# Transposed inputs, a folded LayerNorm and fp16 code transposes in a fused attention and FFN kernel

## The edit

The host hands over x, the context and all weights also in transposed layout, and x in its own layout as well. The query projection multiplies the raw transposed x by a weight whose column means have been taken out (one matmul with ones and one VectorE instruction), and the reciprocal standard deviation is applied when the result leaves PSUM. The integer codes of the FFN get a larger constant added, so that their low fp16 half can be transposed as fp16, and ScalarE turns it back to the integer on the way out. The transposes of the weights, of x and of the context are gone. Rounding of the FFN weights moves from GpSimd to ScalarE, clipping from VectorE to GpSimd, and small scalings of the FFN from VectorE to GpSimd. The schedule begins one slot later in its numbering (slot -1), every sequence is projected in the slot just ahead of its scores, and the FFN weights are requested by the ScalarE queue after the first copy of q.

```diff
+CODE = 16896.0
...
+STEP, ZERO = 512.0, -1536.0
...
+        def codes(words):
+            return words.bitcast(F16)[:, 0::2]
...
-        SLOTS = range(-2, B + 4)
...
+        SLOTS = range(-1, B + 4)
+        A_AT, B_AT = {}, {}
         for t in SLOTS:
-            for kind, b in (("m", t - 1), ("at", t - 3), ("o", t - 3), ("n", t - 2)):
+            for i, kind, b in ((0, "proj", t + 1), (3, "xq", t - 4), (4, "kt", t + 1), (6, "qt", t + 1)):
                 if 0 <= b < B:
-                    b_use[kind, b] = len(b_use)
-        A_AT = {(-2, 1): ("xc", 0), (-2, 3): ("proj", 0), (-1, 3): ("qt", 0),
-                (0, 1): ("xc", 2), (0, 3): ("proj", 2), (0, 5): ("qt", 1)}
-        B_AT = {(-2, 5): ("xc", 1), (-1, 1): ("kt", 0), (-1, 4): ("proj", 1), (0, 2): ("kt", 1)}
-        for t in range(1, B):
-            A_AT.update({(t, i): (kind, f) for i, kind, f in
-                         ((1, "xc", t + 2), (3, "proj", t + 2), (4, "kt", t + 1), (6, "qt", t + 1)) if f < B})
+                    A_AT[t, i] = (kind, b)
+            for i, kind, b in ((0, "m", t - 1), (2, "at", t - 3), (5, "o", t - 3), (7, "n", t - 2)):
+                if 0 <= b < B:
+                    B_AT[t, i] = (kind, b)
...
+        W_ROUND = {(t, i): n for n, (t, i) in enumerate(((2, 3), (2, 7), (3, 3), (3, 7), (4, 3), (4, 7)))}
+        W_CLIP = {(t, i): n for n, (t, i) in enumerate(((2, 5), (3, 1), (3, 5), (4, 1), (4, 5), (5, 1)))}
+        ABS_STEP = {(0, 5): 0, (0, 7): 1, (1, 1): 2}
...
-        TR_STEP = {(B - 1, 1): 0, (B - 1, 2): 1, (B - 1, 4): 2, (B - 1, 5): 3, (B, 1): 4, (B, 2): 5}
...
-            sp.dma_start(wg_raw[:, :].rearrange("p (o h) -> p o h", h=H), wg.rearrange("(o p) h -> p o h", p=P)).then_inc(in_ffn[0], 16)
-            sp.dma_start(wu_raw[:, :].rearrange("p (o h) -> p o h", h=H), wu.rearrange("(o p) h -> p o h", p=P)).then_inc(in_ffn[1], 16)
-            sp.dma_start(wd_raw[:, :].rearrange("p (o h) -> p o h", h=I), wd.rearrange("(o p) h -> p o h", p=P)).then_inc(in_ffn[2], 16)
-            sp.dma_start(lnw_bc[:, :], lnw.partition_broadcast(P)).then_inc(in_lnw, 16)
...
+                if (t, i) == (-1, 6):
+                    act.dma_start(wg_raw[:, :], wgT_in).then_inc(in_ffn[0], 16)
+                    act.dma_start(wu_raw[:, :], wuT_in).then_inc(in_ffn[1], 16)
+                    act.dma_start(wd_raw[:, :], wdT_in).then_inc(in_ffn[2], 16)
+                    act.dma_start(lnw_bc[:, :], lnw.partition_broadcast(P)).then_inc(in_lnw, 16)
...
+            act.dma_start(wq_in[:, :, :], wqT_in).then_inc(in_wq, 16)
+            act.dma_start(wkvT[:, :, :], wkvT_in).then_inc(in_wkv, 16)
+            act.dma_start(CT[:, 0, :, :], cT[:, 0, :, :]).then_inc(in_ct0, 16)
...
-            def round_w(n):
-                if n == 0:
-                    pool.wait_ge(wsc_ready, 1)
-                k = n // (NWP // 3)
-                g.tensor_scalar(wpart(n), wpart(n), wscale[:, k:k + 1], ROUND, ALU.mult, ALU.add).then_inc(w_round, 1)
-            def ternary_w(n):
...
+            def clip_w(n):
+                pool.wait_ge(w_round, n + 1)
+                g.tensor_scalar(wraw(n), wraw(n), ROUND - 1.0, ROUND + 1.0, ALU.max, ALU.min).then_inc(w_clip, 1)
                 pool.wait_ge(w_clip, n + 1)
-                g.tensor_scalar(wpart(n, True), wpart(n), 1.0, -ROUND, ALU.mult, ALU.add).then_inc(w_quant, 1)
+                g.tensor_scalar(wquant(n), wraw(n), 1.0, -ROUND, ALU.mult, ALU.add).then_inc(w_quant, 1)
...
+            def round_w(n):
+                act.wait_ge(wsc_ready, 1)
+                a.activation(wraw(n), wraw(n), ACT.Copy, scale=wscale[:, n // 2:n // 2 + 1], bias=ROUND).then_inc(w_round, 1)
...
-            def evac_xc(f):
-                bank, full, free, uses = front("xc", f)
-                act.wait_ge(full, uses + 1)
-                a.activation(xcT[:, :, :].rearrange("p a b -> p (a b)"), bank[:, :], ACT.Copy).then_inc(free, 1)
...
-            def evac_wT(n):
-                act.wait_ge(t_full, 2 * n + 1)
-                dst = (wgT[:, 0, :], wuT[:, 0, :], wdT[:, 0:IB // 2, :].rearrange("p a b -> p (a b)"))[n]
-                a.activation(dst, ps_a[:, :].bitcast(BF16), ACT.Copy).then_inc(t_act, 1)
...
-            def half_max(b):
-                pool.wait_ge(max_read, 8 * b + 8)
-                if b >= 2:
-                    pool.wait_ge(b_full, b_use["m", b - 2] + 1)
-                g.tensor_scalar(mh[:, b % 2, :], mx[:, b % 2, :, :].rearrange("p j n -> p (j n)"),
-                                1.0 / MSCALE, None, ALU.mult).then_inc(m_half, 1)
...
+                a.activation(mT[:, b % 2, :], ps_b[0:NJ * PL, 0:P], ACT.Copy, scale=1.0 / MSCALE).then_inc(b_free, 1)
...
+                after(g.tensor_scalar(sm[:, n, 0:1], ssq[:, n:n + 1], su_sq[:, n:n + 1], RMS_EPS, ALU.mult, ALU.add))
...
+                g.tensor_scalar(hy[:, n % 2, HALF:I], hw[:, n % 2, HALF:I], sm[:, n, 4:5], ROUND + CODE,
+                                ALU.mult, ALU.add).then_inc(hy_done, 1)
+                g.tensor_scalar(sm[:, n, 6:7], sm[:, n, 5:6], wmean[:, 2:3], 1.0 / QP, ALU.mult, ALU.mult).then_inc(out_scale, 1)
...
+            def evac_xq(n):
+                act.wait_ge(a_full, a_use("xq", n) + 1)
+                a.activation(xqT[:, n, :, :].rearrange("p a b -> p (a b)"), a_h[:, 0:KB * P], ACT.Copy,
+                             scale=STEP, bias=ZERO).then_inc(a_free, 1)
...
+                a.activation(hqT[:, n % 2, :, :].rearrange("p a b -> p (a b)"), ps_pv[:, n % 2, :].bitcast(F16), ACT.Copy,
+                             scale=STEP, bias=ZERO).then_inc(ht_free, 1)
...
-            def norm1(f):
-                dve.wait_ge(rs1_ready, f + 1)
-                if f >= 2:
-                    _, full, _, uses = front("xc", f - 2)
-                    dve.wait_ge(full, uses + 1)
-                v.tensor_scalar(xn[:, f % 2, :], X[:, f, :], mv1[:, f, 0:1], rs1[:, f:f + 1],
-                                ALU.subtract, ALU.mult).then_inc(xn_ready, 1)
...
+            def centre_wq():
+                dve.wait_ge(colsum, 1)
+                dve.wait_ge(in_wq, 16)
+                v.scalar_tensor_tensor(wqT[:, :, :], ps_max[:, 0, 0:H].unsqueeze(1).to_broadcast([P, KB, H]), -1.0 / H,
+                                       wq_in[:, :, :], ALU.mult, ALU.add).then_inc(wq_ready, 1)
...
+                v.tensor_tensor(KV[:, f, :, :, 0:HD], ps_a[:, H:H + P].rearrange("p (m n d) -> p m n d", m=2, d=HD), bias, ALU.add)
+                v.scalar_tensor_tensor(qf[:, f % 2, :], ps_a[:, 0:H], rs1[:, f:f + 1], bias_bc[:, 0:H],
+                                       ALU.mult, ALU.add).then_inc(a_free, 1)
...
-                v.tensor_scalar(xq[:, b, :], xy[:, b % 2, :], ROUND, None, ALU.subtract).then_inc(xq_ready, 1)
...
+                v.tensor_scalar(xy[:, b % 2, :], y, rsx[:, b:b + 1], ROUND + CODE, ALU.mult, ALU.add).then_inc(xy_ready, 1)
...
-            def xc_T(f):
-                bank, full, free, uses = front("xc", f)
-                if uses:
-                    pe.wait_ge(free, uses)
-                pe.wait_ge(xn_ready, f + 1)
-                if f <= 2:
-                    pe.wait_ge((in_c0, in_c1, in_c)[f], 16)
-                for k in range(KB):
-                    T.transpose(bank[:, P * k:P * k + P], xn[:, f % 2, P * k:P * k + P], id_f[:, :])
-                for k in range(KB):
-                    last = T.transpose(bank[:, P * (KB + k):P * (KB + k) + P], C[:, f, P * k:P * k + P], id_f[:, :])
-                last.then_inc(full, 1)
...
+            def project(f):
+                if a_use("proj", f):
+                    pe.wait_ge(a_free, a_use("proj", f))
+                if f <= 2:
+                    pe.wait_ge((in_ct0, in_ct1, in_ct)[f], 16)
+                    pe.wait_ge((in_xt0, in_xt1, in_xt)[f], 16)
+                if f == 0:
+                    pe.wait_ge(in_wkv, 16)
                 for k in range(KB):
+                    mm(ps_a[:, H:H + P], CT[:, f, k, :], wkvT[:, k, :], start=(k == 0), stop=(k == KB - 1))
+                if f == 0:
+                    pe.wait_ge(wq_ready, 1)
                 for k in range(KB):
+                    last = mm(ps_a[:, 0:H], XT[:, f, k, :], wqT[:, k, :], start=(k == 0), stop=(k == KB - 1))
+                last.then_inc(a_full, 1)
...
+            def xq_T(n):
+                pe.wait_ge(a_free, a_use("xq", n))
+                pe.wait_ge(xy_ready, n + 1)
+                for k in range(KB):
+                    last = T.transpose(a_h[:, P * k:P * k + P], codes(xy[:, n % 2, P * k:P * k + P]), id_h[:, :])
+                last.then_inc(a_full, 1)
...
-            def ternary_T(m):
-                n, k = divmod(m, 2)
-                if m == 0:
-                    pe.wait_ge(a_free, len(a_uses))
-                elif k == 1:
-                    pe.wait_ge(t_act, n + 1)
-                else:
-                    pe.wait_ge(t_dve, n)
-                pe.wait_ge(w_quant, NWP // 3 * (n + 1))
-                dst = ps_a[:, :].bitcast(BF16)
```

(146 more changed lines are left out.)

453 lines of the change are left out of this document (145 added, 308 removed).

## What the kernel has to compute

```python
x = x + xattn(layernorm(x), ctx)       # q = X Wq^T + bq; k, v from ctx; masked softmax; Wo
x = x + ffn(layernorm(x))

def activation_quant(x):               # per token
    s = 127 / clip(max(abs(x)), EPS)
    return clip(round(x * s), -128, 127) / s
def weight_quant(w):                   # one scale for the matrix
    s = 1 / clip(mean(abs(w)), EPS)
    return clip(round(w * s), -1, 1) / s
def ffn(x):                            # w_gate, w_up: 1024x256, w_down: 256x1024
    h = silu(bit_linear(x, w_gate)) * bit_linear(x, w_up)
    return bit_linear(rms_norm(h, ln_weight), w_down)
```

## The kernel as it stood

| | |
|---|---|
| time, median of 3 runs | 182.51 us (180.11 to 182.92) |
| span of the profiled execution | 177.5 us |
| TensorE (PE) busy | 152.6 us, 86% |
| VectorE (DVE) busy | 136.9 us, 77% |
| ScalarE (ACT) busy | 101.8 us, 57% |
| GpSimd (POOL) busy | 90.7 us, 51% |
| DMA | 8.19 MB, nearly all of the input in the first 27 us |
| chain that ended last | PE 57%, DVE 22%, ACT 7%, issue 6%, POOL 5%, DMA 2% |

### Profiler output for the unedited kernel

The page is one execution under the profiler, slowest core; times in us unless marked ns, Lnnn a source line. Parts: engine busy times, 40 slices in busy tenths (PEclk is TensorE's granted clock), DMA queues, the critical chain, the costliest instruction groups (busy, mean ns, idle before and its releaser), DMA issues.

```text
span 177.5 us, 2905 instructions
## 1 busy us (share of the span) xinstructions
PE 152.6 (86%) x926; PEld 83.6 (47%) x929; DVE 136.9 (77%) x341; ACT 101.8 (57%) x176; POOL 90.7 (51%) x177
## 2 busy tenths in 40 slices
PE   4786888999999999999997999989857595898572
PEld 0565525445455555564534455444434154475451
DVE  1697897965985988989979985936389979889922
ACT  2312668743763563564563476367775779599750
POOL 3652835429449518792491600401054896889710
PEclk9999999999999999999999999999999879699999
DMA  5789970000000000000000000000000000010011
GB/s 170 110 277 349 357 296 4 0 4 0 4 2 2 0 6 0 0 2 2 4 2 0 0 6 0 0 2 6 0 0 0 0 2 0 21 44 30 30 59 59
DMA packets 7678, 8.19 MB, mean 46 GB/s; under 512 B 1136, under 2 KB 7280, under 8 KB 7664
## 3 DMA queue, kind: packets, MB, share of 16 engines
q1 hardware_dynamic: 7232, 7.62, 13.8%
q10 hardware_dynamic: 432, 0.39, 0.7%
HBM read 6.90 MB, written 1.05 MB: 45 GB/s over the span
## 4 chain that ended last, share of the span: by engine, by line
PE 57%; DVE 22%; ACT 7%; issue 6%; POOL 5%; DMA 2%; DVEq 0%; POOLq 0%; ACTq 0%
PE ps_pv L966 8%; PE ps_max L939 7%; PE ps_exp L952 7%; PE ps_exp L953 6%; PE ps_max L940 6%; PE ps_b L926 4%; DVE wg_raw L787 3%; PE ps_max L1072 3%; PE ps_a L876 2%; PE ps_exp L1074 2%; DVE xn L714 2%; DVE xn L629 2%; DVE hmx L794 2%; DMA X<-in_x 2%; PE ps_b L1094 2%
## 5 line engine op out<-in xcount | busy, mean ns | idle before, releaser
L497 ACT ACTIVATE PT<-ps_exp 128x512 f32<-128x512 f32 x64 | 37.9, 595 | 27.8 <-PE ps_exp L953 27.8
L663 DVE TENSOR_REDUCE mx<-ps_max 128x4 f32<-128x512 f32 x64 | 43.0, 686 | 11.0 <-PE ps_max L940 10.4
L939 PE MATMUL ps_max<-mask_q,id_b 128*128 128x512 bf16 x64 | 24.5, 383 | 1.7 <-DVE mx L663 1.7
L952 PE MATMUL ps_exp<-mask_k,id_b 128*128 128x512 bf16 x64 | 24.3, 380 | 0.1
L953 PE MATMUL ps_exp<-QA,KZ 128*128 128x512 f16 x64 | 24.3, 379 | 0.0
L940 PE MATMUL ps_max<-KZ,QA 128*128 128x512 f16 x64 | 24.3, 379 | 0.0
L378 POOL TENSOR_SCALAR var<-mv 128x1 f32<-128x1 f32 x8 | 1.8, 223 | 35.7 <-DVE mv L709 35.7
L444 POOL TENSOR_TENSOR wu_raw<-wg_raw,lnw_bc 128x1024 f32<-128x1024 f32 (+1 forms) x8 | 17.8, 2223 | 2.8 <-DVE wg_raw L787 2.8
L966 PE MATMUL ps_pv<-PT,V 128*32 128x512 f32 x128 | 17.0, 605 | 0.5 <-ACT PT L497 0.5
L1072 PE MATMUL ps_max<-wgT,xqT 128*128 128x512 bf16 x29 | 10.6, 445 | 5.9 <-DVE wg_raw L787 5.7
L939 PEld LDWEIGHTS ps_max<-mask_q,id_b 128*128 128x128 bf16 x64 | 6.3, 98 | 15.8 <-issue 6.3
(11 more groups left out here) (168 smaller groups left out, 343.3 us busy)
## 6 DMA issues: line engine op xcount, KB each, us to landing
wg_raw<-in_L_ffn_w_gate SPq DMA_DIRECT2D x1, 1024.0 KB, 10.2
wu_raw<-in_L_ffn_w_up SPq DMA_DIRECT2D x1, 1024.0 KB, 11.7
wd_raw<-in_L_ffn_w_down SPq DMA_DIRECT2D x1, 1024.0 KB, 11.4
out<-Y SPq DMA_DIRECT2D x8, 128.0 KB, 1.7
X<-in_x SPq DMA_DIRECT2D x1, 768.0 KB, 8.4
C<-in_ctx SPq DMA_DIRECT2D x1, 768.0 KB, 10.2
lnw_bc<-in_L_ffn_ln_weight SPq DMA_DIRECT2D x1, 512.0 KB, 9.8
X<-in_x SPq DMA_DIRECT2D x2, 128.0 KB, 3.3
```

Of the source, the lines that this page charges most:

```text
L497: a.activation(PT[:, e % 8, :], ps_exp[:, e % 2, :], ACT.Exp, scale=SC).then_inc(exp_done, 1)
L663: v.reduce_max(mx[:, b % 2, :, pl], ps_max[:, n % 2, :].rearrange("p (j k) -> p j k", j=NJ), AX_X).then_inc(max_read, 1)
L939: mm(dst, id_b[:, :], mask_q[:, b, :].unsqueeze(1).to_broadcast([P, NJ, P]), start=True, stop=False)
L952: mm(dst, id_b[:, :], mask_k[:, b, :].unsqueeze(1).to_broadcast([P, NR, P]), start=True, stop=False)
```

## Measured

New time over old: 1.0319, so slower.

The changed kernel takes 185.92 us (median of 4 runs, 185.19 to 187.12); the kernel before, timed beside it, takes 181.88 us (180.11 to 182.92). The ratio is 1.0319, with a 95% interval of 1.0245 to 1.0393: slower, where a gain of 11 us was forecast. The profiled execution has a span of 182.9 us, 5.4 us more than before.

The account below looks back on a forecast made before the run. Three parts had different limits: TensorE in attention, VectorE, ScalarE and GpSimd each nearly full in the FFN periods. Gains of 3.5 (head) + 5 (stages) + 2.5 (FFN) = 11 us gave 171.5 us, range 165.5 to 178.

Parts of the forecast that it names:

- The head: Before the attention stages: first score matmul from 17.86 to near 13.5 us, about 1 us lost again, 3.5 us gained.
- The attention stages: Six stages limited by TensorE: transposes removed, about 1 us lost to rounding on ScalarE, about 5 us gained.
- the transposes of x and context: In the attention stages: four fp32 transposes go, 0.44 us per four, 2.6 us over six stages.
- rounding on ScalarE: In the attention stages: rounding may hold back exponentials, about 1 us lost.
- The part on the ternary transposes: In the attention stages: six groups of eight ternary transposes go, 0.54 us each on the chain, 3.2 us.
- The FFN periods: VectorE, ScalarE and GpSimd each nearly full: only 2.5 us gained, mostly from ScalarE and shorter transposes at the end.
- The way to the other side: Late weights hold ScalarE, GpSimd paces eight FFN blocks at 1 us more each, stages unchanged: 184 us; slower had chance 0.04.
- The late weights: Part of the slower case: FFN weights that land late hold the in-order ScalarE; no size of their own.

## Looking back

### Why the prediction was wrong

**The main cause.** The change made the kernel slower by 3.2%, 5.8 us, mainly by two placements: the transposes of the last token block's codes stand so early in TensorE's program that it sits idle for 8.52 us (4.7 us of the time), and the clip of the FFN weights went to GpSimd, where it takes 3.64 us in place of about 0.7 (3.8 us of the time). Two small scalings per block, moved to GpSimd, cost another 2.1 us. Together they cost more than the removed transposes and the earlier start returned. Parts of the profiled spans, in us, with the time relative to the kernel before:

| kernel | first value product | first to last value product | last value product to end | ratio |
|---|---|---|---|---|
| before | 35.25 | 90.56 | 51.7 | 1 |
| changed | 31.97 | 92.07 | 58.9 | 1.032 |
| changed, clip on GpSimd replaced by multiply/add | 33.78 | 88.47 | 57.9 | 1.011 |
| changed, clips on VectorE | 31.40 | 90.88 | 58.7 | 1.022 |
| changed, last code transposes one period later | 33.95 | 92.07 | 54.2 | 1.012 (no interval) |
| changed, both of the last two | 34.02 | 90.89 | 55.1 | 0.996 |
| as the last, clips and code transposes moved in the stages | 33.45 | 91.18 | 52.5 | 0.997 |
| as that, small scalings back on VectorE | 33.37 | 91.18 | 50.5 | 0.986 |

1. The position of the transposes of the last block's codes is the largest single cost, though not clear of the second within the noise. They stand ahead of the gate matmuls of FFN block 4, while VectorE makes the codes only after its work of the period before. TensorE sat idle for 8.52 us. With those transposes one period later the part after the last value product fell from 58.9 to 54.2 us. With the clips on VectorE in both kernels, the same move lowered the ratio from 1.022 to 0.996, by 2.6%, which is 4.7 us (the medians fell from 183.62 to 180.27 us).
2. The clip on GpSimd is the second. It takes 3.64 us for 128x1024 fp32 values, six times, and holds up the residual and the split of q and k behind it. From 47.96 to 86.56 us the chain of work that ended last names GpSimd alone, and five of the six clips stand on it. With a multiply/add of the same form in its place (so that the weights were not clipped) the pass took 1.10 us and the kernel was 2.1%, 3.8 us, faster. That may be a little too low: in its profile the parts behind the first value product were 4.6 us shorter, and the head was 1.8 us longer, at a lower granted clock.
3. The two small scalings per block on GpSimd cost 2.1 us: putting them back on VectorE lowered the time from 179.59 to 177.41 us.

The first and second add up to 8.5 us, more than the whole loss of 5.8 us (3.2% of 182). That is a sum of two comparisons; no kernel had both gains in full. With the clips on VectorE and the transposes late, the ratio was 0.996 (0.990 to 1.001): the loss was gone, and no gain is shown. A gain, 0.986 (0.982 to 0.989), was measured only when the small scalings were back on VectorE as well.

**The head: right in size, partly by luck.** The prediction gave it 3.5 us: the first score matmul was to move from 17.86 to about 13.5 us, and 1 us was to be lost again because the FFN weights come later. The matmul moved only to 14.52 us, 3.3 us earlier, but nothing was lost behind it, for the first value products start 3.3 us earlier too. Two errors of about 1 us cancelled.

**The attention stages: wrong, and this step failed by an omission.** The prediction said that TensorE is the limit, took off the transposes of x and context (2.6 us) and the ternary ones (3.2 us), and charged 1 us for rounding on ScalarE: 5 us gained. The stages became 1.5 us longer. The clip moving to GpSimd was not in the sum at all, and its price could not be read off the multiply/add passes of about 1.1 us on the same tiles. With a pass of 1.10 us in its place the stages took 88.47 us, 3.6 us less. The Trainium skill, page "GPSIMD Engine Reference", section "Engine selection", gives elementwise additions, multiplications and maxima to VectorE, and says that operations with one input run at roughly line rate on GpSimd. The multiply/add pass, at 1.10 us, does not speak against that; the maximum/minimum pass of the same shape takes 3.64 us, 3.3 times as long, and disagrees, and the measurement decides.

Even with the cheap pass the stages gave 2.1 us (90.56 to 88.47) and not 5. The part on the ternary transposes was nearly right. From the eleventh to the sixteenth group of value products the kernel before took 25.82 us and the changed one 23.34 us, 2.5 us less, where 3.2 was forecast. The transposes of x and context returned little in the end: with the cheap pass in place of the clip, the stage ahead of the first x codes took 12.6 us, and the two with them 13.6 us (13.2 us before), because TensorE waits 0.75 us in each for the quantisation of x, whose transposes now stand in the same stage. Where clips on VectorE stood ahead of the quantisation, that wait was 1.96 us. With the transposes two steps later, the codes met the copy of k in the same PSUM bank, and TensorE waited 1.07 us for that.

**The FFN periods: wrong in sign.** The prediction expected 2.5 us gained, since VectorE and ScalarE were relieved; the part became 7.2 us longer. It looked at how full each engine is and not at the order of the instructions. The earlier transposes of the codes were booked as relief for ScalarE, while for the last block they created the wait of 8.52 us. That GpSimd was nearly full (9.11 of 10 us in one window) was seen, yet its two added operations had no price of their own in the sum; putting them back on VectorE won 2.1 us. The chain of the changed kernel that ended last shows them, here for one block (start, duration, engine, tile, line):

```profile
159.95 2.36 POOL wu_raw L369
162.31 0.67 POOL wd_raw L381
162.98 0.24 POOL sm L383
163.31 0.28 POOL sm L373
163.65 0.55 POOL sm L374
164.67 2.36 POOL wu_raw L369
```

One turn, from one weighting of a block (line 369) to the next, is 4.7 us and all of it is GpSimd; lines 383 and 373 are the added scalings. Before, two undisturbed turns in the same part took 4.3 and 4.0 us.

**The way to the other side: partly right.** The prediction named a way to 184 us, near the measured 185.92: GpSimd becomes the pace of the eight FFN blocks at 1 us more each, with late weights that hold ScalarE and the stages unchanged. The nearness is luck. GpSimd did set the pace, but that cost 2.1 us and not 8; most of the loss came from the clip and from the early transposes, which it did not name. The late weights did not decide: ScalarE waited 5.77 us for the first weight matrix, and the head was still 3.3 us shorter.

**What stays open.** The changed kernel's last transposes and down projections ran at a granted clock of 0.63 (170 us to the end), and eight matmuls of a down projection took 1.86 us there that took 1.03 us elsewhere. The kernel with only the last transposes later had 0.67 in its last 10.2 us and 54.2 us after the last value product; the one with the clips and code transposes moved as well had 1.00 in its last 7.1 us and 52.5 us. So some of the loss in the last part may be the clock's, and no run separates it. Whether the shorter fp16 transposes leave TensorE too idle there was not tried. In the head, too, five of the six variants had their first value product 1.4 to 2.1 us later than the changed kernel. In four of them the granted clock had fallen to 0.59 to 0.73 in a stretch between 10 and 20 us; in the fifth, the last of the table, it had not. Why is not known. Nor was a kernel timed with a clip that is cheap and in nobody's way, the late transposes and the scalings on VectorE all at once.

### What to carry to other kernels

Before an operation moves to another engine, find its own duration there, for that very pair of operations: on the same tile and the same engine the price can differ by more than three times. When an instruction moves earlier on an in-order engine, ask what its producer does first, since everything behind it waits too, even work that needs nothing of it. A share of busy time tells how much an engine can take, but a loss like this one shows only in the waits and in the chain.

### What the runs showed of the hardware

- GpSimd needs 3642 ns for a maximum/minimum pair with constants over 128x1024 fp32 values in place, and 1045 to 1100 ns for a multiply/add pair over the same tile. VectorE needs about 720 ns (683 to 758) for the maximum/minimum pair.
- Two of VectorE's operations were longer while GpSimd worked on memory: a tensor_scalar over 128x256 fp32 values took 1.00 us beside a GpSimd pass of 1.04 us, and 0.35 us without; another took 1.83 us in the FFN part beside one of 2.34 us, and 0.45 us in an attention stage. Both ended 0.15 us after GpSimd's operation. The Trainium skill, page "SBUF — State Buffer", section "Who interferes with whom", says that such an instruction in a two-port mode and GpSimd block each other for a whole instruction; these durations and ends agree with it.
- After TensorE had been idle for 8.52 us, the granted clock was 0.53 in the ten microseconds around its restart, and two gate matmuls took 1.06 us that take 0.59 us at the full clock.
